# Attention with a graph block on one core: the negated maxima carried by the second score product, exponentials over two PSUM banks, three ScalarE jobs moved, the adjacency transposed in two parts

## The edit

- The maximum of each score row is no longer added by its own products. `max_leads` scales the maxima to float16 and repeats each 16 times, `maxima_turned` turns them by eight small products inside the strips (after part 4), and `maxima_rows` writes them, negated, into those halves of the second query operand (`q_two` low) that were copies before. The keys' operand of the second product is a new tile `k_cur`: the keys in one half of the rows and the constant 65504 in the other. ScalarE copies the keys into it for each tile.
- Score groups are taken in pairs that lie in two neighbouring PSUM banks, and one exponential covers both. The values of group 0 are weighed between the third and the fourth pair.
- ScalarE clears the two banks of the weighed values in VectorE's place, and VectorE copies the sums of squares in ScalarE's place.
- The adjacency is transposed in two parts: rows 1 to 3 of its blocks after strip part 0, block 0 after part 2. The first graph product moves from part 0 to part 1, and the wait for the row maxima (`max_done`) stands behind part 0, which shrinks from 40 to 16 shares.
- The second nearest-neighbour block's adjacency row is written behind the attention's result, and the result's rest ahead of a conversion of the next batch's context. Two subtractions or additions of GpSimd are cut into column halves.

```diff
+K_ONE = 65504.0
...
-        ident_bf = sb("ident_bf", [P, P], BF16)
...
-        neg_maxT = sb("neg_maxT", [P, L], BF16)
+        zero_col = sb("zero_col", [P, 1])
+        max_16 = sb("max_16", [L, NH, HD], F16)
+        k_cur = sb("k_cur", [P, KC, 2, P], F16)
...
-        SHARES = (40, 8, 6, 4, 10, 12, 13, 9, 11, 8)
+        SHARES = (16, 24, 8, 5, 11, 12, 13, 10, 12, 9)
...
-        GRAPH_U = {0: 0, 4: 1, 6: 2, 8: 3}
+        GRAPH_U = {1: 0, 4: 1, 6: 2, 8: 3}
         GRAPH_R = {3: 0, 5: 1, 7: 2, 9: 3}
-        ADJACENCY = {1: 0, 2: 1}
+        ADJACENCY = {0: False, 2: True}
+        ADJ_PARTS = 3
+        MAXIMA_AT = 4
...
-        psA, psB = bank("psA"), bank("psB")
-        psS = [bank("psS0"), bank("psS1")]
+        psAB = es.enter_context(nc.psum_tensor("psAB", [P, 2, D], F32))
+        psSS = es.enter_context(nc.psum_tensor("psSS", [P, 2, D], F32))
+        psA, psB = psAB[:, 0, :], psAB[:, 1, :]
+        psS = [psSS[:, 0, :], psSS[:, 1, :]]
...
         adj_banks = [psB, psS[0]]
         a_banks = [*psS, psA, psG[1]]
-        s_banks = [*psS, psA]
+        s_pairs = [psSS, psAB]
+        NP = NG // 2
...
+            pool.memset(k_cur[:], K_ONE)
+            pool.memset(zero_col[:], 0.0)
...
                 pool.wait_ge(xq_hi_ready, c + 1)
-                pool.tensor_tensor(xq_parts[1][:], xq[:], xq_parts[0][:], ALU.subtract).then_inc(xq_ready, 1)
+                for cols in (slice(0, HP), slice(HP, D)):
+                    piece = pool.tensor_tensor(xq_parts[1][:, cols], xq[:, cols], xq_parts[0][:, cols], ALU.subtract)
+                piece.then_inc(xq_ready, 1)
...
-            def adjacency(c, half):
-
+            def adjacency(c, late):
+
+                if late:
+                    sc.wait_ge(adjT_done, (c + 1) * ADJ_PARTS)
+                    sc.activation(adjT[:, :, 0:P], adj_banks[0][:, 0:D // 2].bitcast(F16).rearrange("p (t n) -> p t n", n=P), ACT.Copy).then_inc(adjT_ready, 1)
+                    return
                 if not isinstance(c, int) or c > 0:
                     sc.wait_ge(r_done, c * BLOCKS)
-                for t in range(half * 2, half * 2 + 2):
-                    sc.wait_ge(adjT_done, c * KC + t + 1)
-                    sc.activation(adjT[:, t, :], adj_banks[t % 2][:, 0:D // 2].bitcast(F16), ACT.Copy).then_inc(adjT_ready, 1)
+                for e in range(2):
+                    sc.wait_ge(adjT_done, c * ADJ_PARTS + e + 1)
+                    sc.activation(adjT[:, 2 * e:2 * e + 2, P:D], adj_banks[e][:].bitcast(F16).rearrange("p (t n) -> p t n", n=D)[:, :, P:D],
+                                  ACT.Copy).then_inc(adjT_ready, 1)
...
-                sc.wait_ge(sq_done, b + 1)
-                sc.activation(sq_half[:], psA[:], ACT.Copy).then_inc(sq_ready, 1)
+                sc.wait_ge(neg_max_ready, b * 2 + 2)
+                sc.wait_ge(v_ready, before + n)
+                sc.wait_ge(strip_ready, b * KC + KC - 1)
+                for e in range(2):
+                    sc.activation(psK[e][:, 0:KC * L], zero_col[:].to_broadcast([P, KC * L]), ACT.Copy).then_inc(pv_cleared, 1)
                 with sc.Fori(0, n) as s:
 
-                    sc.wait_ge(pv_done[1], before + s)
+                    sc.wait_ge(s_done, (before + s) * NP)
+                    sc.wait_ge(k_hi_ready, (before + s) * 2 + 2)
+                    for e in range(2):
+                        sc.activation(k_cur[half_rows(e), :, e, :], k_two[half_rows(e), bass.ds(s, 1), :, e, :].rearrange("p s t n -> p (s t) n"),
+                                      ACT.Copy).then_inc(k_cur_ready, 1)
+                    sc.wait_ge(p_ready, (before + s) * NP)
                     sc.activation(mask_cur[:], mask_col[:, bass.ds(s * B + b, 1)], ACT.Copy).then_inc(mask_cur_ready, 1)
                     sc.wait_ge(mask_cur_ready, before + s + 1)
-                    for g in range(NG):
-                        sc.wait_ge(s_done, (before + s) * NG + g + 1)
-                        sc.activation(probs[:, g * GH:g * GH + GH, :].rearrange("p h l -> p (h l)"), s_banks[g % len(s_banks)][:, 0:GH * L], ACT.Exp,
+                    for q in range(NP):
+                        sc.wait_ge(s_done, (before + s) * NP + q + 1)
+                        sc.activation(probs[:, q * 2 * GH:(q + 1) * 2 * GH, :].rearrange("p (e h) l -> p e (h l)", e=2), s_pairs[q % 2][:, :, 0:GH * L], ACT.Exp,
                                       bias=mask_cur[:], scale=SCALE / QK_UP ** 2).then_inc(p_ready, 1)
...
             def query_rests(c):
 
                 v.wait_ge(q_hi_ready, c * KC + KC)
-                for src in range(2):
-                    for dst in range(2):
-                        v.scalar_tensor_tensor(q_two[1][half_rows(dst), src::2, :],
-                                               q_bank[half_rows(src), 0:KC * L].rearrange("p (t l) -> p t l", l=L), QK_UP / W_UP,
-                                               q_two[0][half_rows(src), src::2, :], ALU.mult, ALU.subtract).then_inc(q_lo_ready, 1)
+                for e in range(2):
+                    v.scalar_tensor_tensor(q_two[1][half_rows(e), e::2, :],
+                                           q_bank[half_rows(e), 0:KC * L].rearrange("p (t l) -> p t l", l=L), QK_UP / W_UP,
+                                           q_two[0][half_rows(e), e::2, :], ALU.mult, ALU.subtract).then_inc(q_lo_ready, 1)
+
+            def max_leads(c, tiles):
+
+                v.wait_ge(row_max_ready, tiles)
+                v.tensor_scalar(max_16[:], row_max[:].unsqueeze(2).to_broadcast([L, NH, HD]), 1.0 / (HD * K_ONE), None, ALU.mult).then_inc(max_16_ready, 1)
+
+            def maxima_rows(c):
+
+                v.wait_ge(maxT_done, c + 1)
+                for e in range(2):
+                    v.tensor_scalar(q_two[1][half_rows(1 - e), e::2, :], psK[1][half_rows(1 - e), 0:KC * L].rearrange("p (t l) -> p t l", l=L), -1.0, None,
+                                    ALU.mult).then_inc(neg_max_ready, 1)
 
             def query_rests_diag(c):
-                v.wait_ge(q_lo_ready, c * KC + KC)
+                v.wait_ge(q_lo_ready, c * 2 + 2)
+                v.wait_ge(neg_max_ready, c * 2 + 2)
                 for j in range(GH):
                     v.tensor_scalar(q_diag[1][:, :, j, :], q_two[1][:], head_rows[:, j:j + 1], None, ALU.mult).then_inc(q_diag_lo_ready, 1)
...
             query_leads_diag(0)
             query_rests(0)
-            query_rests_diag(0)
...
                 v.match_replace(marked[:], near8[:], near[:], TAKEN).then_inc(marked_ready, 1)
+                if at != RESULT_AT - 1:
+                    near_adjacent(b, at)
+
+            def near_adjacent(b, at):
+
+                i = NEAR_ORDER[at]
                 v.wait_ge(marked_ready, b * KC + at + 1)
-
                 v.scalar_tensor_tensor(adj[:, i, :], marked[:], TAKEN, ident_wide[:, D - P - i * P:2 * D - P - i * P],
                                        ALU.is_equal, ALU.add).then_inc(adj_ready, 1)
...
+                if first:
+                    max_leads(b, before + n)
+                    maxima_rows(b)
+                    query_rests_diag(b)
...
                     if k == 0 and not first:
                         stack_tail(b)
+                        max_leads(b, before + n)
                         query_leads_diag(b)
                     if k == 1 and not first:
+                        maxima_rows(b)
                         query_rests(b)
                     if k == 2 and not first:
                         query_rests_diag(b)
...
-                v.wait_ge(maxT_done, b + 1)
-
-                if not first:
-                    v.wait_ge(o_done, b)
-                v.tensor_scalar(neg_maxT[0:NH, :], psK[1][0:NH, 0:L], -1.0, None, ALU.mult).then_inc(neg_max_ready, 1)
-                v.wait_ge(neg_max_ready, b + 1)
-                v.memset(psK[1][:, 0:KC * L], 0.0).then_inc(pv_cleared, 1)
...
-                    v.wait_ge(adjT_done, b * KC)
+                    v.wait_ge(adjT_done, b * ADJ_PARTS)
+                v.wait_ge(sq_done, b + 1)
+                v.tensor_copy(sq_half[:], psA[:]).then_inc(sq_ready, 1)
                 v.wait_ge(sq_ready, b + 1)
                 for at in range(KC if last else KC - 1):
                     if at == RESULT_AT:
 
                         result()
+                        near_adjacent(b, at - 1)
+                        result_rests()
                         if not last:
                             convert(b + 1, (2,))
                             tiles = tiles_of(v, b + 1)
-                        result_rests()
                     near_difference(b, at)
-                    if at == 0:
-                        v.memset(psK[0][:, 0:KC * L], 0.0).then_inc(pv_cleared, 1)
                     near_marks(b, at)
...
-            def adjacency(c, half):
-
-                pe.wait_ge(adj_ready, (c + 1) * KC)
-                for t in range(half * 2, half * 2 + 2):
-                    if t >= 2:
-                        pe.wait_ge(adjT_ready, c * KC + t - 1)
```

(116 more changed lines are left out.)

## The program it belongs to

```python
Q = (x @ Wq.T + bq); K = (ctx @ Wk.T + bk); V = (ctx @ Wv.T + bv)     # ctx: (8, 1444, 512), 32 heads of 16
scores = where(mask != 0, Q K^T / sqrt(16), -inf)
y = layernorm(x + softmax(scores) V @ Wo.T + bo) * ln_g + ln_b         # (8, 100, 512)

sq = sum(ctx * ctx, axis=1)                                            # (8, 512)
d2 = sq[:, :, None] + sq[:, None, :] - 2 * einsum('bdn,bdm->bnm', ctx, ctx)
idx = top_k(-d2, 8)
for i in range(4):
    p = leaky_relu(y, 0.01)
    c = w[i] @ p                       # w[i] = fside[i], 100 x 100, for centre and neighbour alike
    g = sum over the 8 neighbours of  w[i] @ p[:, idx]
    y = (c + g) / 9 + y
```

## Baseline

| what | value |
| --- | --- |
| device time, median of 3 runs | 562.96 us (562.61 to 563.47) |
| profiled execution: its own time, its span | 563.63 us, 562.0 us |
| TensorE matmul (PE) busy | 519.4 us, 92% of the span |
| VectorE (DVE) busy | 405.2 us, 72% |
| ScalarE (ACT) busy | 231.9 us, 41% |
| GpSimd (POOL) busy | 219.9 us, 39% |
| mean granted TensorE clock | 0.978 of full speed |
| chain that ended last | PE 70%, DVE 12%, issue 9%, DMA 3%, ACT 2% |
| idle time of PE before the graph's second product (L1081), on the adjacency's copy L586 | 3.9 us in 7 waits, the longest 0.6 us |
| idle time of PE before the transposes of the attention's result rows (L1346) | 3.7 us |

### Profiler output for the unedited kernel

How to read it: one execution, slowest core, us unless ns; L and a number is a source line. 1 busy time by engine, 2 the same in 40 slices (tenths; PEclk the granted TensorE clock), 3 DMA queues, 4 the chain that set the end, 5 groups by cost and what they waited for, 6 DMA issues and landing times.

```text
span 562.0 us, 14805 instructions
## 1 busy us (share of the span) xinstructions
PE 519.4 (92%) x5368; PEld 379.7 (68%) x5369; DVE 405.2 (72%) x874; ACT 231.9 (41%) x438; POOL 219.9 (39%) x296
## 2 busy tenths in 40 slices
PE   5698979999999999999999999999999999999756
PEld 1387847767788576775777577757775778667555
DVE  4757693876977756297698769876987698856564
ACT  3345546422665126642164217421742176224521
POOL 7000028713960012772297229722972297001000
PEclk9798989999999999999999999999999999999969
DMA  8940003130312000213031303130303030000000
GB/s 255 343 137 3 1 1 111 32 112 1 125 34 108 0 0 16 92 46 112 0 109 44 112 0 119 34 112 0 124 29 112 0 124 16 1 1 16 0 2 15
DMA packets 18659, 35.08 MB, mean 62 GB/s; under 512 B 1660, under 2 KB 1760, under 8 KB 18636
## 3 DMA queue, kind: packets, MB, share of 16 engines
q1 hardware_dynamic: 18636, 34.78, 18.9%
HBM read 33.14 MB, written 1.64 MB: 62 GB/s over the span
## 4 chain that ended last, share of the span: by engine, by line
PE 70%; DVE 12%; issue 9%; DMA 3%; ACT 2%; POOL 1%; SPq 1%; DVEq 1%; POOLq 0%; ACTq 0%
PE psK L1100 13%; PE psS L1100 9%; PE psB L1081 8%; PE psK L1219 6%; PE psK L1228 5%; PE psA L1069 5%; PE psS L1362 3%; PE psS L1249 2%; PE psS L1302 2%; DMA ctx<-in_ctx 2%; DVE near L859 1%; POOL ctx_lo L450 1%; DVE marked L869 1%; PE psK L1201 1%; DMA v_stash<-in_ctx 1%
## 5 line engine op out<-in xcount | busy, mean ns | idle before, releaser
L450 POOL TENSOR_TENSOR ctx_lo<-ctx,ctx_hi 128x256 f16<-128x256 f32 x168 | 120.3, 752 | 10.7 <-DVE ctx_hi L717 10.7
L506 POOL TENSOR_TENSOR diag<-strip,ident_half 128x128 f32<-128x128 f32 x32 | 20.5, 645 | 164.9 <-ACT strip L570 164.9
L578 ACT ACTIVATE u_hi<-psA 128x400 f16<-128x400 f32 x28 | 14.1, 504 | 107.6 <-PE psA L1069 107.6
L1100 PE MATMUL psK<-ctx_hi 128*128 128x256 f16 (+1 forms) x165 | 53.2, 323 | 0.1
L1100 PE MATMUL psK<-ctx_hi,ctx_lo 128*128 128x256 f16 (+1 forms) x165 | 53.1, 322 | 0.0
L1100 PE MATMUL psK<-ctx_lo,ctx_hi 128*128 128x256 f16 (+1 forms) x165 | 53.1, 322 | 0.0
L887 DVE TENSOR_REDUCE tile_max<-psS 100x4 f32<-100x512 f32 x48 | 30.9, 687 | 21.0 <-PE psS L1249 20.7
L1100 PE MATMUL psS<-ctx_hi 128*128 128x128 f16 (+1 forms) x176 | 44.6, 275 | 0.0
L1100 PE MATMUL psS<-ctx_lo,ctx_hi 128*128 128x128 f16 (+1 forms) x176 | 44.5, 274 | 0.0
L1100 PE MATMUL psS<-ctx_hi,ctx_lo 128*128 128x128 f16 (+1 forms) x176 | 44.4, 274 | 0.0
L800 DVE TENSOR_TENSOR u_lo<-psA,u_hi 128x400 f16<-128x400 f32 x28 | 16.1, 573 | 39.1 <-ACT u_hi L578 39.1
(11 more groups left out here) (288 smaller groups left out, 1344.6 us busy)
## 6 DMA issues: line engine op xcount, KB each, us to landing
ctx<-in_ctx SPq DMA_DIRECT2D x23, 768.0 KB, 4.7
ctx<-in_ctx SPq DMA_DIRECT2D x7, 512.0 KB
xq<-in_x SPq DMA_DIRECT2D x8, 200.0 KB
xr<-in_x SPq DMA_DIRECT2D x8, 200.0 KB
out<-pts SPq DMA_DIRECT2D x8, 200.0 KB
ctx<-in_ctx SPq DMA_DIRECT2D x21, 72.0 KB
k_stash<-in_L_xattn_Wq SPq DMA_DIRECT2D x1, 1024.0 KB, 9.5
k_stash<-in_L_xattn_Wk SPq DMA_DIRECT2D x1, 1024.0 KB, 11.8
```

The source lines that it names most:

```text
L450: piece = pool.tensor_tensor(ctx_lo[0:rows, i + t, cols], landing(c, o)[0:rows, t, cols], ctx_hi[0:rows, i + t, cols], ALU.subtract)
L506: pool.tensor_tensor(diag[:, i * P:i * P + P], strips[i][:, 0:P], ident_half[:], ALU.mult).then_inc(diag_ready, 1)
L1100: last = nc.tensor.matmul(strip_banks[k % 2][:, 0:D - k * P], left[:, c, k * P:k * P + P], right[:, c, k * P:D], start=i + j == 0, stop=False)
```

## On the chip

The kernel now needs 0.93% less time.

| | device time, median | runs |
| --- | --- | --- |
| before | 562.79 us (561.64 to 563.47) | 4 |
| changed | 556.52 us (555.78 to 557.73) | 4 |

The ratio is 0.9907 with a 95% interval of 0.9889 to 0.9926: faster by 0.93%, or 5.2 us. The profiled execution of the changed kernel took 556.42 us, with a span of 554.5 us.

The account below looks back on a forecast made before the run. The prediction took TensorE to bound the kernel. Its terms summed as -15.9 + 10.8, about -5 us, and it forecast 557.5 us, range 550.5 to 562.5.

Parts of the forecast that it names:

- TensorE bounds the kernel, its queue runs almost without a gap: Through strips and scores TensorE's queue has almost no gap, so the change counts by what it takes from or adds there.
- The scores take 4.8 us where 5.7 stood, 8 us in all: Scores stage: 0.8 us saved for each of eight first tiles, 0.4 for four further ones, with exponentials pacing the stage.
- the 0.85 that was estimated: Scores stage: the estimated time in us between exponentials over two banks.
- The way to the other side that was named: Exponentials over two banks take 1.2 us, the scores stage saves nothing, the wait behind part 0 stays: 565 us.
- Part 0 of the strips ends before the last maximum, 0.9 us of wait in each of seven batches: Strips: part 0 ends at 307.95, the last maximum reduction near 308.83; TensorE's waits cost 6.3 us in all.
- The earlier adjacency gives up to 3.9 us: Adjacency: having it earlier saves up to 3.9 us.
- Eight turning products cost 0.35 us a batch, the longer chain of the first batch 2 us: Added work: turning products cost 2.5 us in all; the first batch's longer chain from maxima to scores costs 2 us.
- Earlier result rows and a shorter VectorE chain give 3 us, the tail 1: Result rows and VectorE's chain may save 3 us more, the tail 1 us.
- the forecast -5 us: Whole kernel: the sum of savings and costs, -15.9 + 10.8, about -5 us.

## Review

### Why the time fell by about as much as predicted, and which terms were wrong

**The main cause.** The changed kernel is 0.93% faster by the ratio (556.5 against 562.8 us in the medians) because two parts of it work together. TensorE no longer adds the negated maxima by 384 products of their own, so the scores end earlier, and VectorE finishes the attention's result before the next adjacency row and before the conversion of the next context, so that what was won there is not lost again before the result rows. In the kernel before, leaving the products out alone gave 0.57%, and in a batch with one tile nothing at all (55.63 us against 55.64): the scores got 0.57 us shorter and the result 0.59 us longer. Over all batches the scores got 7.1 us shorter and the results 4.0 longer. VectorE's new order alone gave 0.54%. Both together gave 1.70% (552.0 us). And the changed kernel with only the order put back was slower than the kernel before, ratio 1.0032. Which half of the order counts differs: in the kernel before with the products left out TensorE stood before the leads of the result rows, behind the adjacency row (4.9 us in six waits, 1.8 before the rests); in the changed kernel with the old order it stood before their rests, behind the conversion (3.9 us in six waits).

**TensorE bounds the kernel, its queue runs almost without a gap.** True for the strips, and too simple for the end of a batch. There VectorE decides when the result rows come: TensorE's gap before them was 3.7 us in all in the kernel before, and 6.7 us once the products of the maxima were left out and nothing else was changed. A small gap on the busiest engine did not mean that the next engine had slack.

**The scores take 4.8 us where 5.7 stood, 8 us in all.** This step failed in its size, by more than half. The stage of a one-tile batch went from 5.81 to 5.45 us, and all scores from 71.7 to 68.0, which is 3.7 us. The 800-column exponential took 0.93 us, and where its scores lay ready the next one started 0.83 us behind it: the 0.85 that was estimated was right. But the exponentials did not set the pace alone, as the forecast had it: in the one-tile batch each started as soon as its own scores were there, 0.04 us behind their end. The first distance, 0.88 us, is the four products of a pair. What was missed for the others is the turn of the banks. Two pairs of banks alternate, the scores of the third and fourth pair can't begin before the exponential two before is done, and so the later exponentials start 1.08 and 1.09 us apart; together 3.05 us, 0.5 more than three distances of 0.85. The weighings behind the last exponential took 0.54 us and not 0.4. With two exponentials of 400 columns for each pair the changed kernel took 560.9 us (ratio 0.9999) and not 556.5, so the merging is needed where two pairs of banks alternate. It is no gain over three single banks in turn: with the products of the maxima left out of the kernel before, eight exponentials of 400 columns took 3.98 us from the start of the first to the end of the last, the four merged ones as long, and that stage was shorter (5.24 us against 5.45). The way to the other side that was named, a merged exponential of 1.2 us, did not come: it took 0.93. The Trainium skill (ScalarE: Activation LUTs, Rules for kernel authors) prices an activation at about 0.3 us plus 0.83 ns for each element; that gives an estimate of 0.97 us for 800 and 0.63 for 400. The traces show 0.93 and 0.595, so the slope agrees and the fixed part was nearer 0.26 here.

**Part 0 of the strips ends before the last maximum, 0.9 us of wait in each of seven batches.** Right: 5.8 us in seven waits of up to 0.8, against 6.3 forecast. It was a plain loss. With 24 shares in part 0 and 16 in part 1 the wait was gone, each strip stage was 0.96 us shorter (6.9 us in all), and the changed kernel took 550.7 us, ratio 0.9789 in place of 0.9907.

**The earlier adjacency gives up to 3.9 us.** The trace agrees: the waits for its copy, 3.9 us, are gone. It was not tried alone.

**Eight turning products cost 0.35 us a batch, the longer chain of the first batch 2 us.** The turning products take 0.30 us a batch, which is near. In the first batch the chain from the maxima to the first score cost 1.2 us (3.14 against 1.92 us from the sums of squares to the first score) and 0.6 us of added wait for the maxima. A third wait there, 0.96 us, was not foreseen: the second pair's scores stood until VectorE had copied the sums of squares, a job moved to it from ScalarE, which it reached only behind a conversion of the next context. Together that is 2.8 us against the 2 forecast.

**Earlier result rows and a shorter VectorE chain give 3 us, the tail 1.** In the traces the result stages of the first seven batches fell by 2.3 us and the last batch behind its weighing by 0.7. But the term was misunderstood: it is less a saving beside that of the scores (in the kernel before the order alone gave 0.54%) than the condition for it. Undone, it cost 7.0 us and not 3. One part of it was not foreseen at all: VectorE would wait 6.8 us over seven batches for the landing of the next context, ahead of the result's rest.

**What the forecast left out.** The first score product had stood behind VectorE's negated maximum (in a middle batch that ended at 337.99 us and the product began at 338.32), and now needs it no more at this place: from the sums of squares to the first score a middle batch took 1.49 us and takes 1.19, seven times up to 0.3. So the forecast -5 us came near the measured time (-5.2 us by the ratio, -6.3 by the medians) partly by luck: terms that were too large, the scores above all, and terms that were left out or too small made up for each other. The terms by themselves give 557.9 us and not the 557.5 that was stated, which changes nothing.

**What stays open.** The adjacency's two parts, the bank clearing on ScalarE, the copy of the sums of squares on VectorE and the cut subtractions of GpSimd were not run alone, nor were the two halves of VectorE's order. The carried maxima were not run with three single banks.

### What to carry to other kernels

Before work is taken from the busiest engine, ask which engine's chain the freed stage hands over to: here, in batches with one tile, the freed time was lost in full in the next stage until that engine's order was changed, and the two edits together gave 1.70% where their sum was 1.11%. Place instructions that others wait for ahead of those that may have to wait for a transfer, above all once the work ahead of them gets shorter. When a wait is moved nearer to its releaser, compare the two ends in the trace: twelve products against eight reductions showed 0.9 us of wait before anything was run, and moving 8 of 120 shares back won 1.2%. When instructions are merged over several banks, count the turns that are left: four exponentials on two pairs of banks took as long as eight on three single banks, 3.98 us.

### What was not expected of the hardware

Activations that follow each other directly start closer together than one lasts: with their scores ready 0.83 us apart at 0.93 us each for 800 columns, 0.48 us apart at 0.59 to 0.64 us each for 400. So one exponential over two neighbouring PSUM banks occupied ScalarE 0.13 us less than two of 400 columns (0.83 against twice 0.48). Its two banks came free 0.15 us earlier, 0.93 us behind its start and not 1.08.
